# Group 0's attention ahead of chain 1's end, group 1 mixed by streams and added before group 0's move, router 1 inside the first piece

### What does this kernel compute?

```python
x = x + _L0_ffn_ref(_L0_cond_ref(x, A, B, ids0), ...)      # low-rank adapters, top-2 of 4 experts
x = x + _L1_ffn_ref(_L1_cond_ref(x, ids1, ...), ...)       # linear + adapters, then four streams mixed
x = x + _L2_ffn_ref(_L2_cond_ref(x, ids2, ...), ...)       # linear + top-2 of 8 experts, then attention over 8 experts
x = x + _L3_ffn_ref(_L3_cond_ref(x, thresholds, ...), ...) # quantise by 8 ranges, then top-1 of 8 experts
```

```python
# layer 1: H_res by 50 rounds of row and column normalisation, per token a 4 x 4 matrix
H_res = (1.0 - g) * I + g * sinkhorn_log(H_res_logits)
x_mixed = jnp.einsum('btij,btjc->btic', H_res, x_streams)   # streams of 128 features
out1 = x_mixed + y_distributed
# layer 2: router (cond), then
scores = jnp.einsum('bsed,bsed->bse', q, k) / math.sqrt(DK)
w = jax.nn.softmax(scores, axis=-1)
combined = jnp.einsum('bse,bser,eor->bso', w, h, Bm)
# layer 3: each |x| is placed among 8 thresholds; its range's delta and zero point quantise it
gi = jnp.sum(jnp.abs(x)[..., None] <= thresholds, axis=-1)
x_quant = jnp.clip(jnp.round(x / d) + zp, 0, N_LEVELS - 1)
```

### What does the change do?

VectorE now takes 40 steps of chain 1 between group 0's second and third score, does the last scores and the attention of group 0, and only then the rest of chain 1. Group 1 is mixed one stream after another (`mix_stream`), so that TensorE turns a stream as soon as it is mixed; its four results go to banks 7, 4, 5 and 6, and the waits on group 0's move between them are dropped. The sum into X comes before group 0's move instead of behind it. Group 1's router product has banks 6 and 7 instead of 2 and 3 and is issued before TensorE's wait for group 0's move. Router 1 stands after the fifth level of group 0's first piece instead of after the piece, and group 1's scores and attention stand around the second piece instead of the second and third; ScalarE's list follows suit.

```diff
@@ -250,7 +250,8 @@
         FOLD_COLS = ((0, F), (F, F + QK), (F + QK, NF))
         FOLDS = (C + 1) * len(FOLD_COLS)
         UPD0_BANKS = ((0, 1, 4, 5), (3, 7, 2, 3))
-        UPD1_BANKS = ((0, 1, 4, 5), (7, 0, 1, 2))
+        UPD1_BANKS = ((0, 1, 4, 5), (7, 4, 5, 6))
+        GATE2_BANKS = ((2, 3), (6, 7))
 
         UPD1_ORDER = [tuple(range(n, NS)) + tuple(range(n)) for n in NS_DVE]
         UPD3_BANKS = ((0, 4, 5, 7), (2, 3, 1, 0))
@@ -510,10 +511,8 @@
 
                 pe.wait_ge(fold2_done, FOLDS)
                 for k, i in enumerate(UPD1_ORDER[g]):
-                    if g and k:
-                        pe.wait_ge(upd_done[2], k)
                     if i < NS_DVE[g]:
-                        pe.wait_ge(mix_step[g], MIX[g])
+                        pe.wait_ge(mix_step[g], NS * T * (i + 1) if g else MIX[g])
                     for t in range(T):
                         dst = bank[UPD1_BANKS[g][k]][:, t * P:(t + 1) * P]
                         if i < NS_DVE[g]:
@@ -530,11 +529,9 @@
                 pe.wait_ge(upd_done[1], (g + 1) * C)
                 if g == 0:
                     pe.wait_ge(y_spread, B)
-                else:
-                    pe.wait_ge(hid_done[1], g)
                 n = E2 + 128
                 for t in range(T):
-                    last = product(bank[2 + t // 2][:, t % 2 * n:(t % 2 + 1) * n],
+                    last = product(bank[GATE2_BANKS[g][t // 2]][:, t % 2 * n:(t % 2 + 1) * n],
                                    [(X[:, c, tile_of(g, t)], w2_gate[:, c, :]) for c in range(C)])
                 last.then_inc(gate2_mm, 1)
 
@@ -609,8 +606,8 @@
             qk2(0)
             update2(0)
             update1(1)
+            gate2(1)
             pe.wait_ge(upd_done[2], C)
-            gate2(1)
             qk2_x(1, 0)
             qk2_x(1, 1)
             qk2(1)
@@ -805,22 +802,20 @@
                 keys2(0, t)
             exp(ex[:, 0], lg_s[:, 0], scale=DK ** -0.5)
             turned(2, 0, hid2T, 128)
-            first, rest = range(5), range(5, LV + LAG)
-            quantise(0, 0)
+            quantise(0, 0, range(8))
             exp(ex[:, 1], lg_s[:, 1])
-            quantise(0, 1, first)
             turned(1, 1, hidT, 128)
-            quantise(0, 1, rest)
+            quantise(0, 0, range(8, LV + LAG))
             keys2(1, 0)
             keys2(1, 1)
-            quantise(0, 2, range(6 + LAG))
+            quantise(0, 1)
             keys2(1, 2)
             keys2(1, 3)
             exp(ex[:, 1], lg_s[:, 1], scale=DK ** -0.5)
-            quantise(0, 2, range(6 + LAG, LV + LAG))
-            quantise(0, 3, first)
-            quantise(0, 3, rest)
+            quantise(0, 2)
+            quantise(0, 3, range(7))
             turned(2, 1, hid2T, 128)
+            quantise(0, 3, range(7, LV + LAG))
 
             act.wait_ge(cp_done, C * (LV - 1))
             for c in range(C):
@@ -1094,6 +1089,18 @@
                 lone_steps(1)
                 dve.wait_ge(H_done, g + 1)
 
+            def mix_stream(i):
+                g = 1
+
+                for n in range(i * NS * T, (i + 1) * NS * T):
+                    j, t = n // T % NS, n % T
+                    if j == 0:
+                        dve.wait_ge(y_spread, g * T + t + 1)
+                    else:
+                        dve.wait_ge(mix_step[g], n - T + 1)
+                    dve.scalar_tensor_tensor(out=mixed[:, g, t, i, :], in0=c1[:, g * T + t, j, :], scalar=H[:, g, t, i * NS + j:i * NS + j + 1],
+                                             in1=mixed[:, g, t, i, :], op0=ALU.mult, op1=ALU.add).then_inc(mix_step[g], 1)
+
             def mix(g, first, end, lone_every=1):
 
                 for n in range(first, end):
@@ -1127,7 +1134,7 @@
 
                 dve.wait_ge(gate2_mm, g + 1)
                 n = E2 + 128
-                ps = [bank[2 + h][:, 0:2 * n].rearrange("p (t n) -> p t n", t=2) for h in range(2)]
+                ps = [bank[k][:, 0:2 * n].rearrange("p (t n) -> p t n", t=2) for k in GATE2_BANKS[g]]
                 for h in range(2):
                     step(dve.tensor_tensor(lg[:, g, 2 * h:2 * h + 2, :], ps[h][:, :, 0:E2], lang_bias[:, g * T + 2 * h:g * T + 2 * h + 2, :], ALU.add))
                 settle()
@@ -1255,26 +1262,27 @@
             lone_steps(16)
             score2(0, 0)
             score2(0, 1)
-            lone_steps(left[1])
-            close_chain(1)
-            mix(1, 0, MIX[1] // 4)
+            lone_steps(40)
             score2(0, 2)
             score2(0, 3)
             attend2(0)
-            mix(1, MIX[1] // 4, MIX[1])
+            lone_steps(left[1])
+            close_chain(1)
+            for i in range(NS):
+                mix_stream(i)
+            update(1, 1, UPD1_BANKS[1], order=UPD1_ORDER[1])
             for c in range(C):
                 update2(0, c)
-            update(1, 1, UPD1_BANKS[1], order=UPD1_ORDER[1])
-            quantise(0, 0)
+            quantise(0, 0, end=5)
             route2(1)
-            quantise(0, 1)
+            quantise(0, 0, first=5)
             score2(1, 0)
             score2(1, 1)
-            quantise(0, 2, end=6)
+            quantise(0, 1)
             score2(1, 2)
             score2(1, 3)
             attend2(1)
-            quantise(0, 2, first=6)
+            quantise(0, 2)
             quantise(0, 3)
             for c in range(C):
                 update2(1, c)
```

### Where does the old version spend its time?

One profiled execution on the slowest core, in us unless ns is written; L12 is line 12 of the kernel. 1 busy time (PEld: TensorE's weight loads), 2 busy tenths in 40 slices (PEclk: granted clock), 3 DMA queues, 4 the chain that ended last, 5 costly groups with the idle time before them and its releaser, 6 DMA issues. The chain is left out here.

```text
span 332.5 us, 4430 instructions
## 1 busy us (share of the span) xinstructions
PE 289.0 (87%) x1328; PEld 164.9 (50%) x1328; DVE 258.5 (78%) x1070; ACT 115.6 (35%) x265; POOL 51.1 (15%) x88
## 2 busy tenths in 40 slices
PE   1784899989998999999879998696959999987995
PEld 1341554535456657554974743345627444453452
DVE  1037800398888999999999889999999799688656
ACT  1020023206322581622900100005579465555500
POOL 8100000000000000000000000006347534490000
PEclk9998799857996999999999999799878999999899
DMA  4921940000000000000000000000000000273006
GB/s 170 281 83 34 400 166 0 0 0 3 1 0 0 3 0 1 2 1 0 1 2 0 0 3 1 0 0 0 0 3 0 1 0 0 75 221 87 3 0 252
DMA packets 7976, 14.91 MB, mean 45 GB/s; under 512 B 3096, under 2 KB 3240, under 8 KB 7568
## 3 DMA queue, kind: packets, MB, share of 16 engines
q1 hardware_dynamic: 6432, 11.84, 10.2%
q0 software_dynamic: 1232, 2.78, 3.3%
q10 hardware_dynamic: 288, 0.01, 0.0%
HBM read 9.38 MB, written 2.10 MB: 35 GB/s over the span
## 5 line engine op out<-in xcount | busy, mean ns | idle before, releaser
L1082 DVE RECIPROCAL sk_r<-sk_s 128x16 f32<-128x16 f32 x196 | 42.3, 239 | 2.4
L1078 DVE TENSOR_REDUCE sk_s<-Pm 128x16 f32<-128x64 f32 x196 | 42.0, 237 | 2.4
L1086 DVE TENSOR_TENSOR Pm<-Pm,sk_r 128x64 f32<-128x64 f32 x196 | 38.8, 220 | 2.4
L357 POOL TENSOR_SCALAR w_base<-c,d_inv 128x512 f32<-128x512 f32 x4 | 3.1, 768 | 213.9 <-DVE c L1173 213.9
L573 PE MATMUL bank<-X,fold_base 128*128 128x512 f32 x64 | 30.6, 623 | 3.7 <-DVE lg L1158 3.7
L374 PE MATMUL bank<-w_ffn,w_base 128*128 128x512 f32 (+1 forms) x96 | 31.4, 486 | 0.0
L437 PE MATMUL bank<-w,X 128*128 128x512 f32 x64 | 30.5, 604 | 0.0
L544 PE MATMUL bank<-fold_base,X 128*128 128x512 f32 x64 | 28.4, 592 | 0.0
L1105 DVE SCALAR_TENSOR_TENSOR mixed<-c,H,mixed 128x128 f32<-128x128 f32 x96 | 26.3, 341 | 0.0
L374 PEld LDWEIGHTS bank<-w_ffn,w_base 128*128 128x128 f32 x96 | 15.9, 191 | 15.3 <-issue 15.3
L573 PEld LDWEIGHTS bank<-X,fold_base 128*128 128x128 f32 x64 | 12.7, 199 | 20.5 <-issue 15.9
(11 more groups left out here) (215 smaller groups left out, 501.5 us busy)
## 6 DMA issues: line engine op xcount, KB each, us to landing
w_ffn<-in_w_ffn SPq DMA_DIRECT2D x1, 2304.0 KB, 11.8
X<-in_x SPq DMA_DIRECT2D x2, 1024.0 KB, 10.9
out_x<-c SPq DMA_DIRECT2D x8, 256.0 KB, 2.1
w<-in_w POOLq DMA_DIRECT2D x1, 1024.0 KB, 7.9
w_base<-in_w_base SPq DMA_DIRECT2D x1, 1024.0 KB, 5.1
mixed<-w_base SPq DMA_DIRECT2D x16, 64.0 KB, 2.7
mixed<-w_base POOLq DMA_DIRECT2D x16, 64.0 KB, 2.4
w_gate<-in_w_gate SPq DMA_DIRECT2D x2, 272.0 KB, 10.4
```

Of the source, the lines that this page charges most:

```text
L357: pool.tensor_scalar(level[v], X3[:, n % C, toks[n // C]], d_inv[:, v:v + 1], ROUND, ALU.mult, ALU.add).then_inc(pool_scaled, 1)
L1078: dve.tensor_reduce(sk_s[:, g], src, X_AXIS, ALU.add).then_inc(sk_step[g], 1)
L1082: dve.reciprocal(sk_r[:, g], sk_s[:, g]).then_inc(sk_step[g], 1)
L1086: dve.tensor_tensor(Pm[:, g], Pm[:, g], sk_r[:, g].unsqueeze(2 if by_col else 3).broadcast_to([P, T, NS, NS]), ALU.mult).then_inc(sk_step[ ...
```

### What were the times without the change?

| what | value |
|---|---|
| median of 3 runs | 333.94 us |
| the profiled execution: its own time, its span | 334.21 us, 332.5 us |
| TensorE, VectorE, ScalarE, GpSimd busy | 289.0 us (87%), 258.5 us (78%), 115.6 us (35%), 51.1 us (15%) |
| mean granted clock of TensorE | 0.933 |
| 204 to 225 us: TensorE busy, VectorE busy, granted clock | 16.59 us, 20.31 us, 0.92 |
| 225 to 240 us: the same | 12.37 us, 14.74 us, 0.89 |
| 240 to 255 us: the same | 11.61 us, 14.45 us, 0.77 |
| 255 to 275 us: the same | 20.00 us, 17.40 us, 1.00 |
| 275 to 290 us: the same | 14.31 us, 11.92 us, 1.00 |
| mean of a chain step (sum, reciprocal, scaling) | 237, 239 and 220 ns |

### What was expected?

VectorE was taken to bound the rearranged stretch, standing still only where TensorE's group 1 attention comes late. Folding 1.5 plus the vanished wait 1.7 less 0.4 for new waits gave 2.8 us saved: 331.2 us, range 329.4 to 334.0.

### What happened to the run time?

The edit saved 1.1% of the run time.

The changed kernel takes 330.01 us (median of 4 runs, 329.92 to 330.20) against 333.75 us for the kernel before in the same comparison: 3.7 us less, ratio 0.9885 with a 95% interval of 0.985 to 0.992. A second comparison on another chip gave 0.989 (0.984 to 0.994). The profiled execution has a span of 328.4 us. In every ratio here, executions more than 1.5% slower than the fastest of the same kernel are left out.

The account below looks back on a forecast made before the run.

Parts of the forecast that it names:

- Six steps folded: Group 0's last two scores and attention: six chain steps at about 0.25 us each vanish in VectorE's gaps, 1.5 us.
- The 1.71 us wait ahead of group 1's move: VectorE's wait there goes, since TensorE has the attention's second half done before the fourth piece ends; 1.7 us saved.
- Group 1's attention ends about 4 us sooner: On TensorE, after router 1 stands 5 us earlier: group 1's attention was to end about 4 us sooner.
- The 1.44 us wait at group 1's last score: VectorE's wait stays or grows because router and pieces reach the scores sooner; 0.4 us taken off for new waits.
- The early sum and the early router product: After the mixing: group 1's sum complete 2.7 us sooner, so its gate product no longer starts after group 0's move.
- The feared other way: TensorE idles during group 1's mixing, its products run slow, VectorE waits about 5 us more at scores: 336 us; slower 0.16.

### Why the prediction's direction and range held, and which step failed

The change was forecast to save 2.8 us, to 331.2 us (329.4 to 334.0); it saved 3.7, to 330.0. The main cause is that TensorE gets group 1's routed values, and so finishes group 1's attention, in time: router 1, set inside group 0's first piece, ends at 238.8 us into the span instead of 245.6, and VectorE's waits of 1.71 us ahead of group 1's move and of 1.72 us at its last two scores are gone. With router 1 put back behind the first piece, and group 1's scores, its attention and ScalarE's list with it, TensorE idled 5.96 us for router 1's result, the waits returned (1.70 and 1.50 us), and the kernel took 334.54 us beside 334.12 for the kernel before; in its trace, of an execution of 333.3 us, 2.4 us were lost. This gain needs group 0's attention in its new place too: with that alone put back the kernel took 334.71 us. The second cause is the folding of six chain steps into VectorE's gaps, 1.5 us.

Router 1's last instruction on VectorE and the two groups of matmuls of TensorE behind it (start, duration, idle time before), first before the change, then after it:

```profile
244.86 0.76 DVE L1143 TENSOR_TENSOR hid<-bank,gates 128x256 f32<-128x256 f32 x2
245.67 1.11 PE L398 MATMUL bank<-ident,hid 128*128 128x128 f32 x4 [2.70 <-DVE hid L1143]
247.47 3.78 PE L549 MATMUL bank<-fold_up,hidT 128*128 128x512 f32 x4 [0.69 <-ACT hidT L681]
```

```profile
238.04 0.76 DVE L1150 TENSOR_TENSOR hid<-bank,gates 128x256 f32<-128x256 f32 x2
239.04 0.60 PE L399 MATMUL bank<-ident,hid 128*128 128x128 f32 x4
240.32 1.98 PE L546 MATMUL bank<-fold_up,hidT 128*128 128x512 f32 x4 [0.69 <-ACT hidT L678]
```

- **Six steps folded, 1.5 us: right.** Attention and mixing were done 1.48 us sooner. With the attention in its new place but no step inside it they were done 1.49 us later again, and the ratio went from 0.9885 to 0.994.
- **The 1.71 us wait ahead of group 1's move goes: right, and too small.** The move itself also went from 3.33 to 2.72 us, since nearly all of its products now lie ready.
- **Group 1's attention ends about 4 us sooner: too small.** Counted from group 0's first score it ended 8.2 us sooner: router 1 started 5.7 us sooner (5 were forecast) and was 0.5 us shorter, and the waits of 1.7 us at the scores went.
- **The 1.44 us wait at group 1's last score stays or grows, 0.4 us off for it: wrong.** This is the step that failed. TensorE had the keys ready in time, and the waits at the last two scores (0.28 and 1.44 us) went. I had expected the router, moved forward, to press on a TensorE as late as before. But TensorE no longer idled for the router's result: before the change it did so for 2.70 us and then ran at a granted clock of 0.53 (245 to 252 us); after it the query and key product for the first two tiles was still running when the result came, and the clock was 1.00 (238 to 246 us). The product of the routed values took 1.98 instead of 3.78 us, and the last key product ended 16.6 us behind the router's result instead of 19.2. The one new wait of such a size, 0.41 us, came at group 0's last score instead.
- **A cost that the sum lacked: 2.6 us in the pieces.** They took 42.1 us instead of 39.6, because more clamps met GpSimd's instructions (medians 0.87 and 0.91 us instead of 0.54 and 0.73). Router 1 got 0.5 us shorter, for the same reason the other way: three of its small steps took 0.41 to 0.64 us beside GpSimd before and 0.19 us after. That the total came near the forecast is partly luck: the waits that went and were not counted (1.7 us and 0.6 in the move) against a cost that was not counted (2.6 less 0.5). The sum as measured is 1.5 + 1.7 + 1.7 + 0.6 - 2.6 + 0.5 = 3.4 us, of 3.5 in the traces from group 0's first score on.
- **The attention's new place was worth more than its folded steps.** With group 0's last scores and attention put back behind the chain's end, all else changed, the kernel took 334.71 us beside 334.12: TensorE then turned group 1's streams only after group 0's move product, at 225.4 us, and VectorE waited 1.21 us for them. The prediction gave this place no worth of its own, only that of the steps.
- **The early sum and the early router product were given a part in the gain that the traces do not show.** Without them, in two traces, group 1's move starts as soon (96.85 and 96.87 us after group 0's first score, against 96.94). In time that kernel, as a ratio to the kernel before, stood at 0.994 and 0.993, the changed one at 0.9885 and 0.989. With TensorE kept running by products that nothing reads it stood at 0.9905, and the slowest of seven executions took 332.0 us, while fourteen of 18 without those products took 332.1 us or more. So the early sum seems to buy slack against a low TensorE clock: in the changed kernel the router product took 6.68 us at a granted clock of 0.55 and was still done 1.3 us ahead of its reader, while without the early sum it was done only 0.6 us ahead after 3.94 us at full clock. No trace of an execution in which that slack ran out was taken, so this is not shown; it rests on the times and the mean clocks, and the intervals of these ratios overlap.
- **The feared other way, that TensorE idles while group 1 is mixed and then runs slow, so that VectorE waits about 5 us more at the scores: its first half came, and cost nothing in the profiled execution.** Group 1's router product took 6.68 us instead of 5.61, but VectorE did not wait for it.

### What carries over to other kernels?

When one engine is busy throughout and waits only for another's late result, move the work that feeds the other engine forward, even into the middle of a longer job, and count what it then leaves unsheltered: here 3.4 us of waits went and the pieces gave back 2.6 us. Small dependent steps vanish in the gaps of other dependent steps, so put the latter where steps are left to fill them. Compare two orders by several executions and their granted clocks, not by one profile: here both profiles of the kernel without the early sum were among its four fastest executions of 18, and so showed none of the time that the others lost.

### What did the runs show of the hardware that I had not expected?

VectorE's clamp of 128 by 512 float32 took 0.52 us alone and about 0.91 us while GpSimd worked on SBUF, and a router step with two SBUF inputs went from 0.43 to 0.80 us, although the two engines shared no data there. TensorE's router product of 32 small matmuls took 3.94, 5.61 and 6.68 us in the traces, the first at full clock, the others behind waits of 2.63 us and of 2.40 and 1.83 us. With a wait of 3.8 us filled by products that nothing reads, the granted clock between 225 and 232 us was 1.00, against 0.78 without them.
